# Moving the projections of a gated recurrence into the next group's experts, and the VectorE steps that serve them

### Which function is being tuned?

```python
def step(S, inp):                       # the recurrence, one token; S is 8x8 per batch and head
    qt, kt, vt, at, gft = inp
    bs1 = jnp.einsum('bhk,bhkv->bhv', kt, S)
    S1 = S + at[..., :, None] * bs1[..., None, :]
    S2 = jnp.exp(gft)[..., None] * S1
    bs2 = jnp.einsum('bhk,bhkv->bhv', kt, S2)
    S3 = S2 + at[..., :, None] * bs2[..., None, :] + kt[..., :, None] * vt[..., None, :]
    o = jnp.einsum('bhk,bhkv->bhv', qt, S3)
    return (S3, o)
...
# the dense mixture ahead of it, w is zero outside the top 2 of the 8 experts
mid = jax.nn.gelu(jnp.einsum('bsd,edf->bsef', h2, e_w1) + e_b1, approximate=False)
eo = jnp.einsum('bsef,efd->bsed', mid, e_w2) + e_b2
moe = jnp.einsum('bse,bsed->bsd', w, eo)
return moe + a
...
x = x + 0.5 * _L1_ffn_ref(_layernorm(x, axis=-1), ...)
x = x + _L1_attn_ref(_layernorm(x, axis=-1), ...)      # q, k, v: silu of projections; k is normalized
x = x + 0.5 * _L1_ffn_ref(_layernorm(x, axis=-1), ...)
```

### What does the change do?

Every group g is now projected inside group g + 1: normalized at the gelu of expert step 11 and projected at step 15 (group 1, whose chunk the recurrence begins with, at steps 4 and 7). Nothing but the last group is projected behind its own experts. The last `down` and the last addition of each group stand inside the next group (at its steps 0 and 5) for odd groups too. The copies into the order by time stand at expert step 13 of group 2 for chunk 0, and at step 27 of groups 4 and 6 for chunks 1 and 2 (before: behind group 1, and at step 7 of groups 4 and 6). VectorE's services in `beside` stand at steps 4, 26, 52, 84 and 106 of a chunk, where they stood at 28, 54, 86, 108 and 123.

```diff
--- before.py
+++ after.py
@@ -431,6 +431,17 @@
 
     def bank(self, g, name):
         return self.BANKS[self.use[g, name] % 2]
+
+    def normed_at(self, g):
+        return 4 if g == 1 else 11
+
+    def projected_at(self, g):
+
+
+        return 7 if g == 1 else 15
+
+    def by_time_at(self, c):
+        return 13 if c == 0 else 27
 
     def gated(self, g):
 
@@ -1785,7 +1796,6 @@
                             pe.matmul(out, pos[:, k, :], zR, start=True, stop=True).then_inc(R.p_done, 1)
 
                 for g in range(S.GROUPS):
-                    beside = use == 0 and g % 2
                     for s, (e, c) in enumerate(order):
                         up(g, e, c)
                         if s == 7 and g == 0:
@@ -1794,25 +1804,23 @@
                             biases(g)
                         if s == 20 and g + 1 < S.GROUPS:
                             turn(g + 1)
-                        if s == 15 and beside:
+                        if use == 0 and g and s == R.projected_at(g - 1):
                             project(g - 1)
                         if s:
                             down(g, *order[s - 1])
-                        elif g and (use or beside):
+                        elif g:
                             down(g - 1, *order[-1])
                         if c == 3 and e and s > 9 and S.scaled(use, g):
                             if e == 2:
                                 add(g, 0)
                             add(g, e - 1)
-                        if s == 5 and beside and S.scaled(use, g - 1):
+                        if s == 5 and g and S.scaled(use, g - 1):
                             add(g - 1, EXPERTS - 1)
-                    if beside:
-                        down(g, *order[-1])
-                        if S.scaled(use, g):
-                            add(g, EXPERTS - 1)
-                        project(g)
-                if use:
-                    down(S.GROUPS - 1, *order[-1])
+                g = S.GROUPS - 1
+                down(g, *order[-1])
+                if use == 0:
+                    add(g, EXPERTS - 1)
+                    project(g)
 
             attention(cau, 0, 0)
             expert_pre(2 * BATCHES)
@@ -2167,9 +2175,9 @@
                 if use == 0:
                     act.wait_ge(loaded, LAST_LOADED)
                 for g in range(S.GROUPS):
-                    beside = use == 0 and g % 2
                     for e in range(EXPERTS):
                         for c in range(CHUNKS):
+                            at = CHUNKS * e + c
                             act.wait_ge(S.up_done, S.result(use, g, e) * CHUNKS + c + 1)
                             act.activation(hid[c % 2], ps[:, c % 2, :], gelu, bias=B1(e)[:, c:c + 1])\
                                 .then_inc(S.gelu_done, 1)
@@ -2177,23 +2185,22 @@
                                 turn(g)
                             if (e, c) == (5, 0) and g + 1 < S.GROUPS:
                                 turn(g + 1)
-                            if (e, c) == (2, 3) and beside:
+                            if use == 0 and g and at == R.normed_at(g - 1):
                                 normed(g - 1)
-                            if (e, c) == (3, 3) and beside:
+                            if use == 0 and g and at == R.projected_at(g - 1):
                                 projected(g - 1)
-                            if (e, c) == (1, 3) and use == 0 and g in (4, 6):
+                            if use == 0 and g in (2, 4, 6) and at == R.by_time_at(g // 2 - 1):
                                 by_time(g // 2 - 1)
                             if c == 1 and e and S.scaled(use, g):
                                 scale(g, e - 1)
-                            if (e, c) == (0, 3) and beside and S.scaled(use, g - 1):
+                            if (e, c) == (0, 3) and g and S.scaled(use, g - 1):
                                 scale(g - 1, EXPERTS - 1)
-                    if beside:
-                        if S.scaled(use, g):
-                            scale(g, EXPERTS - 1)
-                        normed(g)
-                        projected(g)
-                        if g in (1, S.GROUPS - 1):
-                            by_time(g // 2)
+                if use == 0:
+                    g = S.GROUPS - 1
+                    scale(g, EXPERTS - 1)
+                    normed(g)
+                    projected(g)
+                    by_time(g // 2)
 
             attention(cau, 0, 0)
             expert_pre(2 * BATCHES)
@@ -2828,17 +2835,17 @@
                     g = 2 * c + 2
                     if g >= R.GROUPS:
                         return
-                    if at == 28:
+                    if at == 4:
                         add_bank(0, g)
                         stats_of(g)
-                    if at == 54:
+                    if at == 26:
                         silu(g)
-                    if at == 86:
+                    if at == 52:
                         add_bank(0, g + 1)
                         stats_of(g + 1)
-                    if at == 108:
+                    if at == 84:
                         silu(g + 1)
-                    if at == 123:
+                    if at == 106:
                         lengths(c + 1)
 
                 def outer(t):
```

### What does the profiler show before the change?

One profiled execution on the slowest core, in us unless ns is written; L12 is line 12 of the kernel. 1 busy time (PEld: TensorE's weight loads), 2 busy tenths in 40 slices (PEclk: granted clock), 3 DMA queues, 4 the chain that ended last, 5 costly groups with the idle time before them and its releaser, 6 DMA issues.

```text
span 5330.8 us, 114063 instructions
## 1 busy us (share of the span) xinstructions
PE 4408.5 (83%) x43126; PEld 2610.7 (49%) x43126; DVE 3292.6 (62%) x14115; ACT 2603.4 (49%) x5100; POOL 1823.8 (34%) x3734
## 2 busy tenths in 40 slices
PE   3779999999999999984669999788770069999999
PEld 3634555555555555543633446455540034446777
DVE  3177777777777777754047772399899957772111
ACT  0336777777777777761324553444440024553333
POOL 3055666666666666662223221000000022220000
PEclk9879999999999999995768998888885568997999
DMA  3600000000000000001511000100100000000000
GB/s 95 163 11 4 2 12 2 2 12 2 6 8 2 12 2 6 2 2 30 165 29 41 1 1 1 25 13 13 31 17 17 0 12 1 1 1 3 5 5 7
DMA packets 125108, 101.75 MB, mean 19 GB/s; under 512 B 22384, under 2 KB 103568, under 8 KB 124560
## 3 DMA queue, kind: packets, MB, share of 16 engines
q1 hardware_dynamic: 119952, 85.00, 5.8%
q0 software_dynamic: 4608, 9.45, 0.8%
HBM read 74.56 MB, written 19.86 MB: 18 GB/s over the span
## 4 chain that ended last, share of the span: by engine, by line
PE 58%; DVE 19%; ACT 7%; POOL 7%; issue 5%; another core or an unknown queue 1%; DMA 1%; SPq 0%; POOLq 0%; DVEq 0%; ACTq 0%; PEldq 0%
PE ps L1746 6%; PE ps L1738 6%; PE ps L1317 5%; PE ps L1357 5%; PE ps L1302 4%; PE ps L1502 4%; PE ps L1514 4%; PE ps L1278 3%; PE ps L1288 3%; PE ps L1543 2%; PE ps L1187 2%; ACT arena L1928 2%; ACT arena L1910 2%; PE ps L1231 2%; DVE arena L2824 2%
## 5 line engine op out<-in xcount | busy, mean ns | idle before, releaser
L2294 DVE CUSTOM_DVE_ANT_0 arena<-ps,mask_win 128x256 f32<-128x256 f32 (+1 forms) x3072 | 1009.3, 387 | 258.5 <-PE ps L1302 256.7
L1910 ACT ACTIVATE arena<-ps 128x512 f32<-128x512 f32 (+1 forms) x1536 | 752.0, 543 | 567.6 <-PE ps L1317 558.5
L1317 PE MATMUL ps<-arena 32*64 32x384 f32 (+2 forms) x6144 | 743.8, 478 | 74.2 <-ACT arena L1910 73.8
L1302 PE MATMUL ps<-arena 32*64 32x192 f32 (+2 forms) x12288 | 696.6, 324 | 14.4 <-DVE arena L2294 13.8
L1746 PEld LDWEIGHTS ps<-w,arena 128*128 128x128 f32 x4096 | 545.1, 195 | 266.3 <-issue 223.4
L2174 ACT ACTIVATE arena<-ps,eb 128x512 f32<-128x512 f32 x512 | 352.2, 689 | 547.0 <-PE ps L1738 546.9
L2467 DVE CUSTOM_DVE_ANT_0 arena<-ps,mask_cau 128x512 f32<-128x512 f32 (+3 forms) x1024 | 446.7, 487 | 255.3 <-PE ps L1502 252.9
L2027 ACT ACTIVATE arena<-ps 128x512 f32<-128x512 f32 (+2 forms) x768 | 363.1, 526 | 463.9 <-PE ps L1514 463.7
L1746 PE MATMUL ps<-w,arena 128*128 128x128 f32 x4096 | 551.7, 279 | 26.4 <-ACT arena L2174 26.4
L990 POOL TENSOR_SCALAR_AFFINE_SELECT arena<-arena 128x1024 f32<-128x1024 f32 x384 | 420.9, 1096 | 395.4 <-ACT arena L1910 393.8
L1738 PE MATMUL ps<-arena,w 128*128 128x512 f32 x1024 | 535.3, 606 | 0.4
(11 more groups left out here) (348 smaller groups left out, 7820.5 us busy)
## 6 DMA issues: line engine op xcount, KB each, us to landing
w<-in_L_w_dram SPq DMA_DIRECT2D x160, 256.0 KB
ys<-arena SPq DMA_DIRECT2D x10, 512.0 KB, 4.4
hs<-arena SPq DMA_DIRECT2D x16, 256.0 KB, 2.3
w<-in_L_w_dram SPq DMA_DIRECT2D x1, 2048.0 KB
scr_k<-arena SPq DMA_DIRECT2D x8, 256.0 KB, 2.3
scr_v<-arena SPq DMA_DIRECT2D x8, 256.0 KB, 2.9
scr_f<-arena SPq DMA_DIRECT2D x8, 256.0 KB, 3.2
arena<-scr_k SPq DMA_DIRECT2D x8, 256.0 KB, 3.6
```

The costliest lines, as they stand in the source:

```text
L1302: m = pe.matmul(ps[64 * h:64 * h + 64, bank, s.at(v) + lo:s.at(v) + hi], Q[p][r][rows, v, q0:q0 + 64], K[p][r][rows, s.k0 + lo:s.k0 + hi], ...
L1317: m = pe.matmul(out[64 * h:64 * h + 64, :, lo:hi], K[p][r][rows, t.k0 + lo:t.k0 + lo + 64], Q[p][r][rows, 0:2, t.q0 + lo:t.q0 + hi], start ...
L1910: act.activation(PTs[m % L.SLOTS][:, k * w:(k + 1) * w], bank[:, 0:w], exp, scale=-1.0)\
L2294: x = dve.tensor_tensor_reduce(out=seen, in0=bank[:, s.at(v):s.at(v) + s.kw], in1=mask, scale=1.0, scalar=NO_SCORE, op0=ALU.add, op1=ALU.m ...
```

### What were the times without the change?

| | |
|---|---|
| median of three runs | 5259.65 us |
| the three runs | 5256.86 to 5270.74 us |
| profiled execution, which was timed by its span alone | 5330.8 us |
| VectorE busy, share of the span | 3292.6 us, 62% |
| TensorE busy, share of the span | 4408.5 us, 83% |

### What was predicted before the run?

VectorE's recurrence was taken to bound the stage, so only its waits and late start count. Terms 4 + 3 + 12 + 12 + 3 + 2 - 9 gave 27 us, less a little for slack: 5283 us forecast, range 5260 to 5299.

### What happened to the run time?

The edit cost 0.78% of the run time.

| | median | runs |
|---|---|---|
| before | 5258.7 us | 5239.04 to 5270.74, 5 runs |
| changed | 5300.2 us | 5280.9 to 5307.39, 5 runs |
| ratio | 1.0078 | 95% interval 1.006 to 1.0096, that is 32 to 50 us slower |

A forecast was written before the change was run, and what follows sets the result against it.

The forecast's parts named there:

- VectorE's waits and its start alone count, its own operations stay the same: In the recurrence stage, which ends with VectorE's last step, only VectorE's idle time and late start count; its operations stay unchanged.
- The start, forecast 4 us later: Ahead of the recurrence: with group 2's experts filling TensorE's 17.2 us idle stretch, VectorE begins about 4 us later.
- The 3 us more for group 2's `silu`: At VectorE's service for group 2's silu: it waits some 3 us more than before the change.
- 22 steps of 2.07 us against 13 pairs of 2.41 us, a wait of 12 us in chunks 0 and 1 and 3 in chunk 2: At step 52, odd group's bank: TensorE needs 45 us, VectorE returns after 31.3 us plus some 1.5 us of service.
- the slack that was granted to TensorE in chunk 0: Chunk 0 of the recurrence: TensorE may have slack there, so a little was taken off the 27 us sum.
- About 9 us gained, forecast: Inside the recurrence: VectorE's old waits of 2.9 us (bank), 2.0 us (turned keys) and 3.8 us (root) are saved.
- The sum: Whole stage: start, silu, three odd-bank waits and chunk 2's lengths, less the saved waits, make 27 us more.
- About 5253 us if no wait at step 52 appeared: Alternative case: TensorE runs far enough ahead that step 52 has no wait; the 9 us saved remain, about 5253 us.

### Why was the prediction right on the main wait and too small in its sum?

The main cause of the 41.5 us is that VectorE, whose recurrence sets the end of the stage, now comes for the odd groups' banks (the sums of their experts, which `add_bank` adds to the rows) at step 52 of a chunk, 13 pairs of recurrence steps (31.3 us) behind its service at step 26 (`silu`), while TensorE, which works without a gap, needs 44.7 us for the 22 expert steps that the new order puts between the even group's projection and the odd group's last addition. VectorE waited 13.1, 12.6 and 4.7 us there, and 4.2 us at group 2's bank: 34.6 us, where it had waited 2.9. With the three later services moved to steps 64, 94 and 120, and nothing else, the bank waits fell to 4.1 us and the time to 1.0013 (0.9992 to 1.0034) of the kernel before. With the last additions of groups 3 and 5 alone put back behind their own experts the two waits fell to 5.2 us each, and the time to 1.0048 (1.0029 to 1.0067).

Step by step:

- **VectorE's waits and its start alone count, its own operations stay the same.** It held but for 1.5 us: VectorE was busy for 785.8 us from the first squaring of keys to the end of the stage before and for 787.3 us after. The stage grew by 38.7 us, of which 4.5 are the later start and 32.7 the waits.
- **The start, forecast 4 us later.** It was 4.5 us: group 1's projection stands at steps 4 and 7 of group 2, in place of directly behind group 1, and the copy into the order by time at step 13. The 3 us more for group 2's `silu` were 2.9 us (1.85 and 1.01), where before there was no wait.
- **22 steps of 2.07 us against 13 pairs of 2.41 us, a wait of 12 us in chunks 0 and 1 and 3 in chunk 2.** They were 13.1, 12.6 and 4.7 us; the expert steps took 44.7 us where 45 were worked out. This is also where the slack that was granted to TensorE in chunk 0, and that brought the forecast 3 us under its sum, proved to be absent.
- **About 9 us gained, forecast.** This step failed. It counted VectorE's old waits (for a bank, for keys turned into the order by time, for GpSimd's root) as taken away and forgot what comes in their places: the 2.9 us at group 2's bank became 4.2, a new wait that stands in no term of the sum, since VectorE comes at step 4 while TensorE is still a few microseconds from the last addition. Ahead of it TensorE had stood for 4.7 us waiting for a gelu, because ScalarE was at the copy into the order by time, which the change puts into group 2, and at a `scale` behind it (both lines stand below); whether that is the cause of the 4.2 us no run shows. The 2.0 us for turned keys became one of 4.2 us, forecast as 2. Only the 3.8 us for the root were gained, as `lengths` now stands 10 pairs of steps, not two, ahead of `prepare`.
- **The sum.** 27 us were worked out and 24 forecast; the stage shows 38.7. The 11.7 between are 4.2 for the missing bank, 2.2 for the keys, 3.4 for the three banks at step 52, 1.5 for VectorE's own operations, and 0.4 in small parts. The median came out 1.2 us beyond the upper end of the range; that it lies just beyond and not just inside is within the scatter of the runs (5280.9 to 5307.4 us), the shortfall of the sum isn't. The direction and the place of the loss were read rightly; one wait was missing, those at step 52 and for the turned keys came out larger than their terms, and 3 us were taken off for slack that the trace doesn't show.
- **About 5253 us if no wait at step 52 appeared.** This takes the 9 us gained and leaves out most of the 7 us for the later start and `silu`; by the prediction's own terms the case comes to 5258 to 5260 us, hardly a change from 5259.65. The run with the later services, which comes near this case, took 1.0013 of before.

Why TensorE did not have the bank ready sooner although it idled for 78.0 us of this stage: the sum of a group is gathered in one bank, so group 5's biases waited 44.5 us for VectorE to free it at step 4 of chunk 1, and then the whole of group 5 from its step 9, the projection of group 4 and the first six steps of group 6 had to fit between step 4 and step 52. The two engines waited for each other in turn within one chunk. What a second bank would give no run shows. The Trainium skill, Perfetto Trace Analysis, section "Optimization Strategy", advises to look at the gaps of the engine that binds, and to find the semaphore and the instruction that end them. The trace bears that out here: what ended VectorE's gaps was TensorE's last addition of a group, and moving three services away from it took 30.5 of the 34.6 us.

The clock had next to no part in the waits at step 52 of chunks 0 and 1: over the 22 expert steps ahead of them the granted clock was 0.99 (3446.2 to 3492.1 us) and 1.00 (3655.6 to 3700.8 us), the 2.4 GHz level. It was lower behind the gaps: 0.53 from 3625.4 to 3632.0 us, behind the gap of 44.5 us, and 0.50 for the 5.3 us behind the gap of 4.7 us in group 2, both about the 1.2 GHz level. Eight matmuls of a `down` took 2.08 us behind either gap and 1.05 us later. ScalarE's copies and TensorE's first `down` behind the gap in group 2:

```profile
3359.34 5.61 ACT L2172 ACTIVATE arena<-arena 128x1024 f32<-128x1024 f32 x3
3366.96 2.08 PE L1757 MATMUL ps<-w,arena 128*128 128x128 f32 x8 [4.74 <-ACT arena L2182]
```

By an estimate from these rows (5.3 us at half of the clock) group 2 lost some 2.6 us to the lower clock, which can be a part of the 4.2 us at its bank. The Trainium skill, TensorE: Matmul & The Clock Gate, section "What's actually happening", names 1.2 GHz for an idle engine and 2.4 GHz for a busy one, and the trace agrees.

Two runs show that each half of the change alone loses as much as both together, in other places. With the services back at 28, 54, 86, 108 and 123 under the new order the time was 1.0084 (1.0052 to 1.0116) of before: the banks then cost 8.8 us, but the turned keys 24.4 (11.9 and 12.5), because ScalarE's copy at expert step 27 comes late for `lengths` at step 123. With the new services under the old order it was 1.0085 (1.0055 to 1.0114), 31.8 of its 48.0 us for banks at that of group 2, whose experts start late there. The order of the work and the steps at which VectorE serves it have to be set together.

Not settled is what remains with the steps matched, 7 us by the ratio and 2.6 us by the stage: the interval includes none. No run moved the start alone, and the wait of some 4 us at group 2's bank was left in place in all runs with the new order but the one with the old steps.

### What carries over to other kernels?

Where one engine serves another at fixed points of its own loop, write down for each pair of services how long the other engine works between them, and space the services by that: here 44.7 us of expert steps were given 26 recurrence steps, 31.3 us. A wait that a change takes away is a gain only once the service at its new place has been checked for a wait of its own. And filling the idle time of an engine that doesn't bind need not pay: of the 17.2 us that TensorE idled ahead of group 2 the new order left 4.7, but VectorE began 4.5 us later and TensorE then idled 78.0 us for the one accumulator bank, so that even with the steps matched no gain was measured.
